# Scaled output's high and low parts ahead of the hT exchange, and one head's halving additions moved from GpSimd to VectorE

### What is the reference?

```python
h = jnp.concatenate([x, latents], axis=1)
q = (latents @ q_w + q_b).reshape(b, k_len, NH, DH)
kv = (h @ kv_w + kv_b).reshape(b, p + k_len, NH, DH, 2)
kmat, v = (kv[..., 0], kv[..., 1])
attn = jnp.einsum('bkhd,bnhd->bhkn', q, kmat) / DH
full_mask = jnp.concatenate([attention_mask.astype(bool), jnp.ones((b, k_len), bool)], axis=-1)
attn = jnp.where(full_mask[:, None, None, :], attn, -jnp.inf)
attn = jax.nn.softmax(attn.astype(jnp.float32), axis=-1).astype(q.dtype)
attn_out = jnp.einsum('bhkn,bnhd->bkhd', attn, v).reshape(b, k_len, H)
attn_out = attn_out @ out_w + out_b + residual
```

### What was edited?

The items N and NL of unit u-1 move from behind AV to a place ahead of K, and so ahead of the four HT items in a step that has them; this is their order on ScalarE and VectorE (TensorE, GpSimd and SyncE have no work in N and NL). GpSimd's share of the halving additions goes from four heads to three; the fourth head of unit u-1 is added by VectorE in step u, behind the second pair of score maxima (the code for that was there, with an empty range). TensorE waits for both engines' additions before the sums.

```diff
-    POOL_HEADS = 4
+    POOL_HEADS = 3
...
         out += [("SM", u, 0)] + s_part(3)
-        out += [("K", u + AHEAD, 0)] * project
+        out += [("N", u - 1, 0), ("NL", u - 1, 0)] * (u > 0) + [("K", u + AHEAD, 0)] * project
         if g == 0 and more:
             out += [("HT", b + 1, x) for x in range(FT)]
         out += [("STACK", u + AHEAD, 0)] * project
-        out += [("AV", u, 0)] * (u + 1 < UNITS) + [("N", u - 1, 0), ("NL", u - 1, 0)] * (u > 0)
+        out += [("AV", u, 0)] * (u + 1 < UNITS)
         out += [("ADD", u, k) for k in range(POOL_HEADS)] * (u < DIRECT)
...
                 if 0 < u <= DIRECT:
                     pe.wait_ge(added, POOL_HEADS * u)
+                    pe.wait_ge(added_vector, (HPG - POOL_HEADS) * u)
```

### What does the profiler show before the change?

The page is one execution under the profiler, slowest core; times in us unless marked ns, Lnnn a source line. Parts: engine busy times, 40 slices in busy tenths (PEclk is TensorE's granted clock), DMA queues, the critical chain, the costliest instruction groups (busy, mean ns, idle before and its releaser), DMA issues.

```text
span 1472.6 us, 20440 instructions
## 1 busy us (share of the span) xinstructions
PE 1339.2 (91%) x7808; PEld 885.9 (60%) x7808; DVE 797.0 (54%) x976; ACT 667.9 (45%) x1211; POOL 663.5 (45%) x672
## 2 busy tenths in 40 slices
PE   5798989898989897899999999999999999999893
PEld 3575767676767675678888888764344444344331
DVE  5456566666565667331232321257777777677730
ACT  3333433333434345443233222327776776766661
POOL 3256555665656561434101003421764765656443
PEclk9899999999999998999999999999999999999976
DMA  5434333333434335330202004324556546546411
GB/s 184 112 73 122 87 102 87 101 94 95 108 96 110 87 95 155 101 118 24 86 0 87 1 8 136 58 56 77 113 100 125 117 96 139 118 74 122 98 33 58
DMA packets 71472, 134.56 MB, mean 91 GB/s; under 512 B 17944, under 2 KB 23456, under 8 KB 71376
## 3 DMA queue, kind: packets, MB, share of 16 engines
q1 hardware_dynamic: 62864, 123.15, 34.0%
q0 software_dynamic: 8224, 9.52, 2.4%
q10 hardware_dynamic: 288, 0.59, 0.2%
HBM read 56.65 MB, written 13.21 MB: 47 GB/s over the span
## 4 chain that ended last, share of the span: by engine, by line
PE 61%; POOL 10%; DMA 9%; DVE 7%; SPq 5%; issue 4%; ACT 3%; POOLq 0%; ACTq 0%; DVEq 0%
PE ps L25 15%; PE ps L26 13%; PE ps L27 13%; PE ps L1107 5%; PE ps L1118 5%; SPq L213 4%; POOL a_PT L458 3%; DVE a_hT_lo L387 2%; PE ps L315 2%; POOL a_PT L461 2%; PE ps L301 2%; PE ps L271 2%; DMA a_flat<-sums_rows 2%; PE ps L280 1%; DMA a_QKS<-a_mrow 1%
## 5 line engine op out<-in xcount | busy, mean ns | idle before, releaser
L1202 DVE TENSOR_REDUCE a_mx<-ps 128x2 f32<-128x1024 f32 x243 | 293.6, 1222 | 91.6 <-PE ps L1088 91.5
L1166 ACT ACTIVATE a_PT<-ps 128x512 f32<-128x512 f32 x512 | 273.0, 595 | 111.8 <-PE ps L1107 111.3
L1107 PE MATMUL ps<-a_QKS 49*128 49x512 f32 x512 | 199.3, 465 | 19.9 <-DMA a_QKS<-a_mrow 8.4
L398 DVE TENSOR_REDUCE a_mx<-ps 128x1 f32<-128x512 f32 x256 | 162.5, 684 | 89.2 <-PE ps L271 88.9
L1107 PEld LDWEIGHTS ps<-a_QKS 49*128 49x128 f32 x512 | 83.0, 190 | 181.4 <-ACT a_PT L1166 120.6
L1088 PE MATMUL ps<-a_QKS 48*128 48x512 f32 x486 | 186.8, 464 | 4.5 <-DVE a_mx L1202 2.7
L740 DVE TENSOR_TENSOR m_g_lo<-m_g,m_g_hi 128x512 fp32r<-128x512 f32 x64 | 48.1, 752 | 256.4 <-ACT m_g_hi L691 255.9
L359 ACT ACTIVATE a_PT<-ps 128x512 f32<-128x512 f32 x256 | 133.1, 608 | 102.0 <-PE ps L301 102.0
L458 POOL TENSOR_TENSOR a_PT<-a_PT 128x512 f32<-128x512 f32 x112 | 148.4, 1325 | 16.0 <-PE ps L315 16.0
L684 ACT ACTIVATE m_g<-ps,m_b_col 128x512 f32<-128x512 f32 x64 | 44.1, 690 | 234.3 <-PE ps L27 234.1
L1118 PE MATMUL ps<-a_PT,a_V 128*32 128x512 f32 x1024 | 140.5, 621 | 0.2 <-ACT a_PT L1166 0.2
(11 more groups left out here) (141 smaller groups left out, 2621.2 us busy)
## 6 DMA issues: line engine op xcount, KB each, us to landing
a_QKS<-a_srcM SPq DMA_DIRECT2D x128, 128.0 KB, 4.9
a_QKS<-a_srcA SPq DMA_DIRECT2D x126, 96.0 KB, 2.1
a_QKS<-a_srcB SPq DMA_DIRECT2D x126, 96.0 KB, 2.1
a_QKS<-a_srcC SPq DMA_DIRECT2D x126, 96.0 KB, 2.1
a_V<-hT SPq DMA_DIRECT2D x32, 256.0 KB, 3.3
m_stage<-w SPq DMA_DIRECT2D x16, 512.0 KB, 4.6
a_QKS<-a_srcA SPq DMA_DIRECT2D x64, 128.0 KB, 4.6
a_recips<-recips_rows POOLq DMA_DIRECT2D x32, 256.0 KB, 3.9
```

What stands on the lines that cost most here:

```text
L398: dve.tensor_reduce(mx[:, q, x:x + 1], psum[:, GEN[(n + q) % len(GEN)], :], AX_X, ALU.max).then_inc(gen_released, 1)
L1107: pe.matmul(psum[:, bank, :], QKS[rows, slot, pair, L + kt * P:L + (kt + 1) * P], QKS[rows, slot, pair, 0:L], start=True, stop=True).then_ ...
L1166: act.activation(PT[:, kt, 2 * a + pair, :], psum[:, c.piece % ST_BANKS, :], ACT.Exp, scale=SCALE).then_inc(ring_done, 1)
L1202: dve.tensor_reduce(mx[:, v % 2, q, pair:pair + 3:2], psum[:, bank:bank + 2, :], AX_X, ALU.max).then_inc(gen_released, 1)
```

### What were the times without the change?

| what | value |
| --- | --- |
| time, median of 3 runs | 1479.85 us (1478.96 to 1481.1) |
| time of the profiled execution | 1474.68 us |
| its span | 1472.6 us |
| PE busy | 1339.2 us (91%) |
| DVE (VectorE) busy | 797.0 us (54%) |
| ACT (ScalarE) busy | 667.9 us (45%) |
| POOL (GpSimd) busy | 663.5 us (45%) |
| mean granted TensorE clock | 0.960 |

### Faster or slower?

New time over old: 0.9844, so faster.

| kernel | time, median | runs | ratio to before (95% interval) |
| --- | --- | --- | --- |
| before | 1479.70 us | 4 (1478.96 to 1481.1) | |
| changed | 1457.08 us | 4 (1451.78 to 1461.02) | 0.9844 (0.9811 to 0.9876) |

The change makes the kernel faster, by 22.6 us in these runs; later runs of the same two kernels on one chip gave 31.7 us (the fifth experiment). The time forecast was 1442 us with a range of 1430 to 1460 us. The profiled execution of the changed kernel took 1457.68 us.

The account below looks back on a forecast made before the run. The prediction took TensorE to bound the kernel around the change. Its terms, -46 (stalls and clock) + 5 (waits left) - 8 (GpSimd waits) + 6 (additions) + 5 (transfers) = -38 us, gave 1442 us, range 1430 to 1460 us.

Parts of the forecast that it names:

- The stalls: TensorE's six waits before the output projection, 4.5 us each, would vanish with the low part run before the exchange.
- The clock behind the stalls: After each of six stalls, TensorE's half-clock stretch was taken to cost 3.2 us, which the new order would save.
- the forecast 46 us: At the six exchanges, stall and half-clock loss together come off the path: 6 x (4.5 + 3.2) = 46 us.
- The wait left behind: VectorE still subtracts before freeing the next score bank: 0.8 us of wait at each exchange, 5 us back.
- The low part ahead of K's split: It would delay the stack transfers by about 0.25 us a unit, 5 us in all.
- The additions: GpSimd's fourth head moves to VectorE: 8 us of row-sum waits saved, 6 us charged for 28 pairs, 56 us busy.
- the idle time that the forecast named: VectorE's 2.40 us idle before the reductions at 193.22 us, where the added halving pairs, some 2 us each, would stand.
- The strongest way to the other side: Stack transfers and VectorE become the limit: 56 + 5 us against 46 us regained, 1495 us; slower by over 0.2%: 0.05.

Follow-up runs that it names:

- the fifth experiment: The changed kernel run again with no edit, on another chip than the other experiments: 1446.66 us beside 1478.34 us for the kernel before, ratio 0.9798.

### Why was the prediction right in direction and range, and too large in size?

**The cause of the gain.** In the kernel before, VectorE's order had the scaled output's low part behind the four subtractions that make the next batch's hT low part, 5.2 us together. Once per batch TensorE reached the output projection first and waited 4.5 us, six times, 27.1 us in all, and then ran 3.4 to 5.9 us at half clock. With the parts ahead of the exchange, the projection starts with no wait and the clock stays at full rate there. The new order alone, with GpSimd keeping all its additions, brought the first stage's end forward by 31.3 us and the whole kernel from 1478.5 to 1442.4 us. The stalls were named rightly from the profile of before, and so was the fact that the low part's input was there early: 7.2 us before the low part started.

**The clock behind the stalls was over-priced.** The forecast took one stall, with 6.5 us at half clock behind it, and multiplied it by six: 3.2 us each. Behind that stall TensorE ran 5.9 us at half rate. The next exchange showed a clock of 0.76 over 7 us, 3.4 us at half rate, and the exchanges alternate between the two kinds: the steps took 23.3 or 24.7 us in turn. At half its length for each stretch the mean loss is an estimated 2.3 us, so between 5 and 6 of the forecast 46 us were never there. The Trainium skill (TensorE: Matmul & The Clock Gate, section "HAM oscillation — how this bites in real kernels") prices a stretch at half clock at half its length. The alternating steps come near it: 2.3 us more at half rate, on average, went with 1.45 us more step, where half would be 1.15.

**The wait left behind was under-priced.** 0.8 us was allowed at each exchange for the score banks that still come after the subtractions; it was 0.92 + 0.19 us, 6.7 us together instead of 5. The steps with an exchange gave 33.5 us (31.9 with the order alone), where 41 were forecast. From the parts, 27.1 us of stall less 6.7 of new wait plus an estimated 13.7 of clock make 34.1; the last 0.6 to 2.2 us are not accounted for.

**The low part ahead of K's split costs nothing that the steps show.** 5 us were charged for delayed transfers, 0.25 us a unit (over the 28 units that have both, that would be 7). With the order alone the regular steps kept their length, 14.7, 14.9 and 16.5 us.

**The additions were forecast to gain 2 us and cost 1 to 4.** The forecast was 8 us saved on GpSimd's wait and 6 us spent on VectorE, and this step failed. The move by itself left the kernel at 1481.2 us beside 1478.5 (ratio 1.0004, 0.9972 to 1.0037), with the first stage ending 4.2 us later; on top of the new order it ended 1.3 and 3.9 us later in two executions. The 28 pairs (one addition of 512 columns, one of 256) were busy for 46 us, not 56, and most of that did lie in VectorE's idle time. But it was not the idle time that the forecast named. In the kernel before, VectorE idled for 2.40 us and then took four score maxima in a row, from 193.22 us on; the forecast put the pair into those 2.40 us, and it stands between the second maximum and the third. In the changed kernel the 2.40 us are still idle, and the last two maxima, which TensorE needs, come after the pair; the idle time that shrank is the 2.45 us behind the maxima, to 0.28 us. The line from before that shows it, and the same place in the changed kernel:

```profile
198.16 0.48 DVE L392 SCALAR_TENSOR_TENSOR a_srcC<-ps,a_bias,a_srcA 128x256 fp32r<-128x256 f32 x1 [2.45 <-ACT a_srcA L348]
```

```profile
190.99 1.29 DVE L399 TENSOR_REDUCE a_mx<-ps 128x1 f32<-128x512 f32 x2 [2.40 <-PE ps L271]
192.19 1.07 DVE L418 TENSOR_TENSOR a_PT<-a_PT 128x512 f32<-128x512 f32 x1
193.29 1.40 DVE L421 TENSOR_TENSOR a_PT<-a_PT 128x256 f32<-128x256 f32 x1
194.61 1.28 DVE L399 TENSOR_REDUCE a_mx<-ps 128x1 f32<-128x512 f32 x2
196.16 0.48 DVE L393 SCALAR_TENSOR_TENSOR a_srcC<-ps,a_bias,a_srcA 128x256 fp32r<-128x256 f32 x1 [0.28 <-ACT a_srcA L349]
```

This is the step in which GpSimd also adds the bias rows, at the same moment, and that wasn't seen:

```profile
192.67 3.15 POOL L468 TENSOR_TENSOR a_xb<-a_xb,a_bo 128x512 f32<-128x512 f32 x2
```

The pair takes 2.5 us there, against 1.1 us where GpSimd is idle (0.68 + 0.42 us), and GpSimd's two bias additions 3.15 us against 2.52 before. TensorE then waits 0.5 us for the sums' input, 0.5 us for the maxima behind it and 0.4 us for a bank, where it had waited 0.6 us for GpSimd: 0.8 of the 1.0 us by which this step grew. In the step without bias rows the pair takes 1.5 us (1.07 + 0.43), none of these waits appears, and the step is 0.5 us shorter than before. So it is six times 1.0 us more against six times 0.5 us less. No run took the bias additions away, so that they are the cause is read from the traces and not tested by itself. The Trainium skill (SBUF — State Buffer, section "Who interferes with whom") says that a VectorE instruction with two inputs in SBUF contends with a GpSimd instruction that reads SBUF. The 256-wide addition at 1.40 us beside the bias additions, against 0.42 us alone, agrees.

**The strongest way to the other side did not come about.** It was that 56 us of additions and 5 us of delayed transfers would land on the path and make the kernel slower. With a second head moved as well, 28 more pairs made the first stage only 4.2 us longer.

**The size of the whole.** 22.6 us were measured in one set of runs and 31.7 us in another, against 38 forecast. The first stage gives 27.3 and 29.9 us in the two profiles; the rest of the difference between the two sets is scatter of the third stage, which the forecast didn't reckon with: the same changed kernel took 433.6 us there in one execution and 423.5 us in another, kernels with the old order 422.2 and 428.7 us, and with the new order alone 428.0 us. So the first measured time lay near the upper end of the range, and the second near the forecast. The second comes so near in part by luck: the exchanges gave 7.5 to 9.1 us less than forecast and the additions cost 3 to 6 us more, against 5 us charged for transfers that cost nothing, and scatter of the same size lies on top.

### What carries over to other kernels?

Look in every engine's order for a short instruction that the busiest engine waits for and that stands behind a long batch of work it doesn't need; its input's time against its own start (here 7.2 us) is the room to move it, and here moving it lengthened no regular step. Price the half-clock stretch behind a stall from several stalls, not from one, as stalls of equal length were followed by stretches of 3.4 us and of 5.5 to 5.9 us. When work is moved to an engine with idle time, look at whether it stands in front of or behind the instructions that the busiest engine needs, and at what the neighbouring engine does in each step: here the step in which GpSimd added bias rows at the same moment grew by 1 us, and more than undid what the relief of GpSimd gave elsewhere.

### What did the runs show of the hardware?

One program, executed again on the same chip, scattered by 1.3% (the kernel before: 1474.36 to 1493.31 us in nineteen executions). Two profiled executions of the changed kernel, on which 14.3 us lie between the spans, differed by 10.0 us in the third stage alone, whose mean clock was 0.96 in one and 0.98 in the other over some 430 us.

A 4.5 us stall of TensorE was accompanied by half clock each of the six times, for 3.4 and 6.8 us in turn. The short stretches began 0.3 to 0.4 us after TensorE had started again, the long ones 0.9 to 1.4 us before it did. The 0.9 to 1.0 us waits that took the stall's place were not followed by half clock once. A wait of 1.53 us near the end of the first stage was followed by 3.4 us at half clock in one execution of the changed kernel and by none in the other.

VectorE's fp32 addition of two SBUF operands, 128x256, took 0.42 us with GpSimd idle and up to 1.40 us beside GpSimd's additions; 128x512 took 0.68 us, and 1.07 to 1.51 us beside them.
